# Moving the router's transposes and logits two groups further from the norms of their chunk

### What is the reference?

```python
xn = _layernorm(x, axis=-1)
x = x + _L0_gnn_ref(xn, edge_index, ...) + _L0_mix_ref(xn[None], ...)[0]
x = x + _L0_ffn_ref(_layernorm(x, axis=-1)[None], ...)[0]

# of _L0_ffn_ref: the router
logits = xt @ Wr + br
probs = jax.nn.softmax(logits, axis=-1)
top_p, top_idx = jax.lax.top_k(probs, TOP_K)
```

### Which lines change?

ROUTED is the table of the groups at which TensorE and ScalarE do a chunk's router work. For chunks 0, 1 and 2 it stands now three groups behind the norms instead of one, for chunk 3 two groups instead of one; chunks 4 and 5 are as before. All instructions stay the same and only their place in the programs of TensorE and ScalarE differs, with the counts of two waits that are worked out from the table: that of `turn` for the logits copied so far, and that of `route` for the pairs of tiles turned so far.

```diff
     NORMED = {25: 0, 33: 1, 39: 2, 47: 3, 50: 4, 52: 5}
-    ROUTED = {26: 0, 34: 1, 40: 2, 48: 3, 51: 4, 53: 5}
+    ROUTED = {28: 0, 36: 1, 42: 2, 49: 3, 51: 4, 53: 5}
```

### What did one profiled run look like?

The page is one execution under the profiler, slowest core; times in us unless marked ns, Lnnn a source line. Parts: engine busy times, 40 slices in busy tenths (PEclk is TensorE's granted clock), DMA queues, the critical chain, the costliest instruction groups (busy, mean ns, idle before and its releaser), DMA issues.

```text
span 1231.0 us, 25528 instructions
## 1 busy us (share of the span) xinstructions
PE 952.5 (77%) x7703; PEld 786.8 (64%) x7704; DVE 655.9 (53%) x1693; ACT 381.4 (31%) x971; POOL 578.0 (47%) x539
## 2 busy tenths in 40 slices
PE   5886656689978599699599553259999999999993
PEld 5875535467766488577487443147777777777782
DVE  5862344346564746735744544955555555555551
ACT  1320232122232423322411211024454444545451
POOL 0007777667777767736447500023334334333321
PEclk9997867779988789879789685569999999999997
DMA  8135866667667433423325405012223233332324
GB/s 210 52 108 154 296 197 222 229 210 234 206 207 268 149 93 119 139 69 109 120 70 208 152 25 227 0 39 51 58 51 58 57 55 60 54 61 53 58 39 129
DMA packets 91193, 150.76 MB, mean 122 GB/s; under 512 B 25190, under 2 KB 65213, under 8 KB 91070
## 3 DMA queue, kind: packets, MB, share of 16 engines
q0 software_dynamic: 30720, 69.24, 22.3%
q1 hardware_dynamic: 59808, 80.30, 20.1%
q10 hardware_dynamic: 606, 0.45, 0.2%
HBM read 115.87 MB, written 37.28 MB: 124 GB/s over the span
## 4 chain that ended last, share of the span: by engine, by line
PE 65%; DVE 15%; issue 6%; ACT 6%; DMA 5%; POOL 1%; DVEq 0%; POOLq 0%; SPq 0%; ACTq 0%
PE bank L1072 15%; PE bank L879 14%; PE bank L1084 12%; PE bank L968 4%; PE bank L958 3%; PE bank L937 2%; PE bank L988 2%; DMA wall<-in_L_ffn_W 2%; PE bank L826 2%; PE bank L1012 2%; PE bank L1053 2%; DMA xtile<-in_x 1%; PE bank L938 1%; PE bank L969 1%; PE bank L1013 1%
## 5 line engine op out<-in xcount | busy, mean ns | idle before, releaser
L595 POOL DMA_INDIRECT wall<-h_table,wall x416 | 427.3, 1027 | 205.4 <-issue 147.6
L1072 PE MATMUL bank<-acc,wall 128*128 128x128 f16 x2688 | 340.4, 224 | 0.2
L1084 PE MATMUL bank<-wall,acc 128*128 x1344 | 322.0, 275 | 2.8 <-DVE acc L1612 2.2
L1072 PEld LDWEIGHTS bank<-acc,wall 128*128 x2688 | 223.7, 98 | 45.3 <-issue 1.3
L879 PE MATMUL bank<-wall 128*128 128x256 f32 x832 | 212.1, 413 | 16.0 <-DMA wall<-h_table,wall 12.9
L879 PEld LDWEIGHTS bank<-wall 128*128 128x128 f32 x832 | 170.0, 209 | 48.9 <-DMA wall<-h_table,wall 13.0
L612 POOL DMA_INDIRECT y_sum<-acc,dest_i x56 | 89.4, 1597 | 228.8 <-DVE acc L1621 150.3
L796 ACT ACTIVATE acc<-bank,acc 128x128 f32<-128x128 f32 x448 | 121.6, 382 | 181.0 <-PE bank L1072 181.0
L1299 DVE SCALAR_TENSOR_TENSOR acc<-bank,mhi,acc 128x256 f32 x52 | 25.1, 483 | 239.6 <-PE bank L879 218.5
L1084 PEld LDWEIGHTS bank<-wall,acc 128*128 128x128 f16 x1344 | 130.1, 97 | 7.8 <-issue 3.3
L605 POOL DMA_INDIRECT xn<-x_rows,take_i x56 | 58.9, 1053 | 138.9 <-DVE take_i L1583 123.3
(11 more groups left out here) (293 smaller groups left out, 1213.3 us busy)
## 6 DMA issues: line engine op xcount, KB each, us to landing
wall<-in_L_ffn_W SPq DMA_DIRECT2D x32, 512.0 KB, 6.4
w_pair<-wall SPq DMA_DIRECT2D x32, 512.0 KB, 3.7
wall<-w_pair SPq DMA_DIRECT2D x16, 1024.0 KB, 11.2
acc<-in_L_ffn_b SPq DMA_DIRECT2D x56, 128.0 KB, 3.1
wall<-h_table,wall POOLq DMA_INDIRECT x416
h_table<-acc SPq DMA_DIRECT2D x5, 640.0 KB, 5.9
out_x<-y_sum SPq DMA_DIRECT2D x1, 3125.0 KB, 12.2
xtile<-in_x SPq DMA_DIRECT2D x24, 128.0 KB
```

Of the source, the lines that this page charges most:

```text
L595: g.indirect_dma_start(ring[:, g_ % SLOTS * GT + j, :], None, table, bass.IndirectOffsetOnAxis(ap=src_i[:, e:e + 1].bitcast(U32), axis=0)) ...
L1072: ins = mm(bank[2 * a + m // 4][:, m % 4 * P:(m % 4 + 1) * P], pairs[:, e, k, wh, m * P:(m + 1) * P], xeT[a][xh][:, k * P:(k + 1) * P], st ...
L1084: ins = mm(bank[4 + a][:, 0:D], h_pair[a][xh][:, m * P:(m + 1) * P], pairs[:, e, K + m * D // BLK, wh, m * D % BLK:m * D % BLK + D], start ...
```

### How fast was the old version?

| what | value |
|---|---|
| device time, median of 3 (range) | 1232.59 us (1229.65 to 1232.62) |
| the profiled execution: time, span | 1232.96 us, 1231.0 us |
| busy of the span: PE, DVE, POOL, ACT | 77%, 53%, 47%, 31% |
| chain that ended last: PE, DVE, issue, ACT, DMA | 65%, 15%, 6%, 6%, 5% |
| gathers, first and last issue | 91.7 us, 699.2 us |
| GpSimd's gathers from 330 to 710 us: waiting for TensorE's group sums | 48.4 us, 6 times |
| router's transposes (line 1006) | 50, first at 418.3 us, last at 758 us |

### Did it help?

Run time went down by 1.2%.

| | before | after |
|---|---|---|
| device time, median of 4 | 1231.46 us (1229.65 to 1232.62) | 1216.74 us (1215.57 to 1217.84) |
| span of the profiled execution | 1231.0 us | 1215.9 us |
| mean granted clock of TensorE | 0.870 | 0.883 |

The kernel became 14.7 us faster: the ratio is 0.9882, with a 95% interval of 0.9862 to 0.9901. The forecast was 1221 us, with a range of 1209 to 1228.

What follows compares the result with a forecast made beforehand. TensorE was taken to set the pace, stopped by VectorE and ScalarE once per chunk. Gains of 3.5, 2.5, 3.5 and about 3.5 us in chunks 0 to 3, 13 less 1 for loose ends, gave 1221 us, range 1209 to 1228.

Steps and rivals of the forecast that it cites:

- earlier restart of TensorE: Chunk 0, after the norms: the next group starts at about 420.8 instead of the restart at 426.68, 5.9 us earlier.
- exposed transposes: Router's transposes that ran inside the wait are now exposed: eight need about 1.4 us at full clock.
- hand-overs: Router's hand-overs to ScalarE, ordered after the mixer work: cost about 1 us.
- clock's term: After the restart: clock gives little; mixer work runs as long at 1.2 GHz, then the router at 2.4 GHz.
- The sum: Chunks 0 and 2 gain 3.5 us each, chunk 1 2.5, chunk 3 about 3.5: 13 us, less 1 for loose ends.
- The way in which it was to end slower: Lower clock outlasts the move, router exposed at 1.2 GHz: some 6 us more in three chunks, 1238 us; slower 0.06.
- The gathers: GpSimd's gathers, which waited 48.4 us for TensorE, can follow its earlier work.

### Why was the prediction right, and where its terms were not?

- **The main cause is the earlier restart of TensorE, as forecast.** A chunk's norms stop TensorE, and in the old order the next thing in its program was the router, which waits for ScalarE's normalized rows and then for ScalarE's copies; ScalarE did those copies behind a tile of the mixer (TensorE waited 6.27 us for them in chunk 0). In the new order the next thing is a group's sums, which need only one-hot tiles that VectorE writes right after the norms. The forecast for chunk 0 was 5.9 us earlier. Measured from the start of the norms, TensorE's router could go on after 426.68 - 404.17 = 22.5 us, and now the group goes on after 422.68 - 405.84 = 16.8 us: 5.7 us earlier. With TensorE kept at full clock through the stops of both orders by filler matmuls, the new order was still 11.4 us faster (1212.8 against 1224.2 us), of 14.7 us without filler (1216.7 against 1231.5 us); some 1.8 of the 11.4 us are due to filler that ran over in the old order.
- **The exposed transposes were priced too high.** The forecast took off 1.4 us for eight transposes and 1 us for hand-overs. From the first transposes to the first logits the new order takes 443.67 - 441.21 = 2.5 us, while the old one took 427.84 - 426.68 = 1.2 us behind its last wait. So 1.3 us became newly exposed, not 2.4. Eight transposes took 1.09 us, and the mixer's work on ScalarE, which the 1 us was meant for, left waits of 0.46 and 0.47 us, of which the old order had the second too.
- **The clock's term was wrong in its shape.** The forecast let the lower clock last as long after the new restart as after the old one, where TensorE ran at 0.50 from 426.68 to about 440.4, and let the whole router run at 2.4 GHz. In the rows the clock was back near 425.6, 3 us behind the restart, as the group's matmuls ran; in the old order it had come back only about 5 us into those same matmuls, after all the logits. And it fell a second time during the logits, from about 446.1 to 452.9. The first error made the forecast gain too small, the second too large. In chunk 0 the logits took 449.25 - 443.67 = 5.6 us instead of 435.21 - 427.84 = 7.4 us, 1.8 us gained. But two groups were now slowed in part, where it had been one: 5.14 + 5.52 us against 6.27 us and 3.72 us for a group at full clock, 0.7 us lost. The clock's term is thus 1.1 us gained, which the forecast had put at nothing.
- **The sum.** For chunk 0 that is 5.7 - 1.3 + 1.1 = 5.5 us, as measured; 3.5 was forecast. The chunks gained 5.5, 3.4, 4.4 and 3.1 us, where 3.5, 2.5, 3.5 and 3.5 were forecast, and the last looks right by luck. In chunk 3, which has no mixer work around it, the forecast had group 50 come 3.5 us earlier. From the start of the norms it came after 697.44 - 668.04 = 29.4 us instead of 714.48 - 679.72 = 34.8 us, 5.4 us earlier, but the second fall of the clock made its matmuls take 5.97 us instead of 3.69, 2.3 us longer.
- **The way in which it was to end slower did not come.** It wanted the router exposed at 1.2 GHz throughout. The router did run partly at 1.2 GHz: the first three tiles' logits took 0.85 to 0.93 us each, the last two 1.47 us each. But this was cheaper than the old order, in which all five took 1.47 us.
- **The gathers followed,** as the forecast had it: GpSimd still waited 31.7 us for TensorE between 330 and 710 us, after 48.4 us before.

The Trainium skill, "TensorE: Matmul & The Clock Gate", section "What's actually happening", says that "the default state is throttled, and activity releases the throttle". The trace agrees for the stop itself, where the clock went to 0.50 while TensorE had nothing to do (in the kernel before 0.00 us busy from 412 to 414, at a mean of 0.77) and came back behind the restart. That sentence alone does not account for the second fall: in the changed kernel the profile has TensorE busy for 2.00 of 2.00 us ahead of it (444 to 446) and for 6.00 of 6.00 us behind it.

### What carries over to other kernels?

Behind a wait that another engine sets, put first the work that needs the least from that engine; work that needs a further round trip goes a step later, where its rows lie ready and its hand-overs are short. One step of distance gave nearly all here (1219.3 us against 1216.7 us with two, which the runs do not tell apart). When work is moved, follow the clock row by row: a change of order moves the slow stretches as well as the waits.

### What did the runs show of the hardware that was not expected?

TensorE's clock fell in the middle of work that the profile counts as busy. The router's logits are f32 matmuls with 8 columns; entered at 1.00, they saw the fall 2.2 to 3.2 us after the first of them at chunk 0 in the changed kernel and in both kernels with filler, though in the latter TensorE had waited for at most 0.83 us at a time in the 20 us before. With filler in the old order it came at chunk 2 only as the logits ended, near 612.1 us. In the kernel before, entered at 0.50, the clock stayed there through all logits and rose only during the group's sums behind them. The runs do not tell how far the transposes and the short hand-overs just ahead of the logits take part in the fall.
